# A graph network's node sums: six of nine rows split into high and low parts, in place of four

## The chip, the cores and the metric

The kernel runs on one core of a Trainium2 chip. The core has five engines that run side by side, each with its own stream of instructions in a fixed order: TensorE (PE; its weight loads are listed apart as PEld), VectorE (DVE), ScalarE (ACT), GpSimd (POOL) and SyncE (SP), which issues most transfers. Engines wait for each other through semaphores. Transfers (DMA) move data between memory and the on-chip SBUF. TensorE writes its products to PSUM. The metric is the device time of one execution in microseconds (us).

## The reference

There are four stages on 3125 nodes of 256 features: an attention layer, a mixture of eight experts with a capacity, an edge convolution over 53125 edges, and a dense mixture of eight experts. The change touches the third one:

```python
row, col = (ei[0], ei[1])
filt = jax.nn.silu(rbf @ Wf1 + bf1) @ Wf2 + bf2
msg = x[col] * filt
agg = jax.ops.segment_sum(msg, row, num_segments=x.shape[0])
h = jax.nn.silu(agg @ Wu1 + bu1) @ Wu2 + bu2
...
return x + bn
```

`agg` is a sum over edges: each node gets the sum of the messages of its edges. The result is wanted at float32 precision.

## The kernel before

**The edge stage has two passes.** The first goes through the edges in 104 chunks of 4 x 128, makes the messages on TensorE, ScalarE and VectorE, and GpSimd writes each message as a row of 258 words (256 features, its node's number, its slot) to `msg_d` in memory. The rows are sorted into 25 blocks, one for 125 nodes, each with room for 18 x 128 rows.

**The second pass, which the change touches, sums each block.** A block is read in two halves. One half is a tile `half_in` of 128 partitions with 9 rows each (`ROWS_IN`), 1161 KB. There are 50 halves. A sum over rows that belong to a node is a matrix product: VectorE builds `owner` (`half_owners`, L2019), which holds for each of the 9 rows a 128 x 125 matrix of ones and zeros, and TensorE multiplies it with the row's 256 features and adds up the results of 18 rows in one PSUM bank (`block_sum`).

TensorE has two ways for such a row. As **float32** (L1177) it is one product in the code, which the hardware runs as two recorded matrix instructions. As **float32r**, a type with fewer mantissa bits, it is split: ScalarE copies the row to float32r (`half_high_copy`, L1507, tile `half_high`), VectorE subtracts the copy from the row (`half_lows`, L2024, tile `half_low`, in the place of the row itself), and TensorE multiplies the high part (L1180) and the low part (L1181) with `owner`, one instruction each. Ones and zeros are exact in either type. Of the 9 rows the first four (`SPLIT`) are split, the other five are float32. On TensorE the float32 rows of a half come first and the split ones after them.

**What the order rests on.** Each engine takes half after half. VectorE does `owner` of half i, then the low parts of half i. ScalarE makes the high parts up to two halves ahead of the one that TensorE works on, and once a block it copies the sums to `node_sum` (L1513) and, when TensorE has transposed them (L1190), to `aggT` (L1520). There are `NB` = 5 tiles for `half_in`/`half_low` and `NH` = 3 each for `half_high` and `owner`. So SyncE issues the load of half i (L736) when TensorE has done half i-5 (`half_mm`), and VectorE and ScalarE can begin half i when TensorE has done half i-3. TensorE waits for `owner_ready` ahead of L1177 and for `half_lowered` ahead of L1180.

**Between the halves stand the node layers.** After the 7th block and then each fifth one, TensorE runs `first_layer` for five blocks, and `second_layer` two blocks later (both are recorded at L1106). ScalarE works on their results (L1450, L1457) and VectorE takes statistics (L2033). The last ones of them follow the last block. After that come a batch normalization over all nodes and the dense experts, which take the rest of the time.

Of the kernel before, what the change touches and what calls it, by code (L numbers as in the profile page):

```python
# [81 lines left out]
ROWS_IN = PER_PART // 2  # L82
NB = 5
NH = 3
SPLIT = 4
FOLD = 5
FOLDS = TILES // FOLD

# [31 lines left out]
def build(nc, A, out):  # L120
    with ExitStack() as ctx:
# [82 lines left out]
        def place(name, at, shape, dt=F32):  # L204
            return nc.alloc_sbuf_tensor_at(name, shape, dt, offset=base + 4 * at)
# [87 lines left out]
        half_low = [place(f"half_low{j}", 12688 + j * BW, [HALF, ROWS_IN, MSG_ROW], F32R) for j in range(NB)]  # L293
        half_high = [place(f"half_high{j}", 12688 + NB * BW + j * SPLIT * D, [HALF, SPLIT, D], F32R) for j in range(NH)]
        OWN = 12688 + NB * BW + NH * SPLIT * D
        owner = [place(f"owner{j}", OWN + j * (ROWS_IN * P + 3), [HALF, ROWS_IN, P], F32R) for j in range(NH)]
# [655 lines left out]
        def _(pe):  # L952
# [216 lines left out]
            def block_sum(j):  # L1169
# [3 lines left out]
                for h in range(2):  # L1173
                    i = 2 * j + h
                    pe.wait_ge(owner_ready, i + 1)
                    for r in range(SPLIT, ROWS_IN):
                        pe.matmul(bank[j % 2][0:P, 0:D], owner[i % NH][:, r, :].bitcast(F32), half_in[i % NB][:, r, 0:D], start=h == 0 and r == SPLIT, stop=False)  # L1177
                    pe.wait_ge(half_lowered, i + 1)
                    for r in range(SPLIT):
                        pe.matmul(bank[j % 2][0:P, 0:D], owner[i % NH][:, r, :], half_high[i % NH][:, r, :], start=False, stop=False)  # L1180
                        ins = pe.matmul(bank[j % 2][0:P, 0:D], owner[i % NH][:, r, :], half_low[i % NB][:, r, 0:D], start=False, stop=h == 1 and r == SPLIT - 1)  # L1181
                    ins.then_inc(half_mm, 1)
# [1015 lines left out]
```

## Time and profile before

| | us |
|---|---|
| median of 3 runs | 1816.78 |
| lowest and highest | 1814.35, 1819.56 |
| the profiled execution's own time | 1817.36 |
| its span, first to last instruction | 1815.6 |
| PE busy in the span | 1421.9 (78%) |
| DVE busy | 1163.4 (64%) |
| ACT busy | 991.6 (55%) |
| products of the second pass begin | 1091.23 |
| the last node layer of the pass begins | 1289.17 |

The profile is of one execution. Times in it count from its first instruction. The span leaves out 1.8 us of the execution's own time. A group of instructions is named by line, engine, operation and tiles; "idle before" is the time for which the engine stood still ahead of them, with what ended it. A matmul's recorded duration reaches beyond the start of the next one, since matmuls are pipelined, so the pace of a series is read from the distance of starts.

### The profile page before, as it was taken

The numbers are of one execution on the slowest core, as the hardware profiler recorded it, in microseconds if no ns is written. First come the engines' busy times: TensorE is split into PE (matmuls) and PEld (weight loads), VectorE is DVE, ScalarE is ACT, GpSimd is POOL, SyncE is SP. The second block draws the span as 40 slices with busy tenths as digits, with TensorE's granted clock in tenths as the row PEclk, the third lists the DMA queues.
The fourth block names the chain that finished last, engine by engine and source line by source line (L and its number), as shares of the span: only waits on it lengthen the run. The fifth ranks groups of instructions, "written<-read, shape, count | busy, mean of one in ns | idle before, by whom it ended". The sixth has DMA issues, their size and how long they took to land.

```text
span 1815.6 us, 34214 instructions
## 1 busy us (share of the span) xinstructions
PE 1421.9 (78%) x9211; PEld 1290.0 (71%) x9211; DVE 1163.4 (64%) x2506; ACT 991.6 (55%) x1866; POOL 635.7 (35%) x575
## 2 busy tenths in 40 slices
PE   4303229999048888888888859999779999999998
PEld 3203219998048888888888858888557799999997
DVE  5475787777637776677776758656464555555554
ACT  1212116666037777777777744444426566666664
POOL 0085342222427777777777760000100001111100
PEclk9655559999569999999999989999869999999999
DMA  6456048334346666666666649877100000000001
GB/s 176 129 189 189 26 149 277 127 122 157 112 133 197 202 196 193 201 198 197 201 198 193 198 148 401 306 287 277 49 18 1 1 19 18 18 18 18 1 0 71
DMA packets 117024, 254.61 MB, mean 140 GB/s; under 512 B 27860, under 2 KB 64462, under 8 KB 110542
## 3 DMA queue, kind: packets, MB, share of 16 engines
q1 hardware_dynamic: 88240, 189.72, 33.8%
q0 software_dynamic: 28704, 63.94, 9.6%
q8 instruction: 36, 0.59, 0.1%
q14 instruction: 44, 0.36, 0.1%
HBM read 157.00 MB, written 98.21 MB: 141 GB/s over the span
## 4 chain that ended last, share of the span: by engine, by line
PE 48%; DVE 13%; issue 8%; ACT 5%; DMA 3%; DVEq 1%; SPq 0%; POOL 0%; ACTq 0%; POOLq 0%
PE psum L566 31%; PE psum L1177 6%; DVE msgs L1996 5%; PE psum L1106 2%; DVE xws L1981 2%; ACT eh L1486 2%; PE psum L1161 1%; PE psum L1160 1%; PE psum L1181 1%; PE psum L1180 1%; DVE xn L1630 1%; ACT ends_x L1493 1%; DMA xn_d<-xn 1%; PE psum L1308 1%; DMA msg_d<-msgs 1%
## 5 line engine op out<-in xcount | busy, mean ns | idle before, releaser
L925 POOL DMA_INDIRECT msg_d<-msgs x416 | 423.2, 1017 | 170.7 <-DVE msgs L1996 127.8
L566 PE MATMUL psum<-wf2s,eh 128*128 128x256 f32 x2496 | 374.2, 286 | 100.5 <-DVE xws L1981 100.3
L566 PEld LDWEIGHTS psum<-wf2s,eh 128*128 128x128 f32 x2496 | 326.9, 191 | 121.7 <-DVE msgs L1996 94.0
L2127 DVE TENSOR_TENSOR h<-h_full,h 128x500 fp32r<-128x500 f32 (+1 forms) x224 | 152.5, 685 | 181.1 <-ACT h L1598 181.1
L1493 ACT ACTIVATE ends_x<-psum 128x256 f32<-128x256 f32 x416 | 161.8, 389 | 141.6 <-PE psum L1161 135.3
L1598 ACT ACTIVATE h_full<-psum,shf,scl 128x500 f32<-128x500 f32 (+1 forms) x224 | 163.0, 728 | 125.9 <-PE psum L566 124.4
L941 POOL CAST dw<-dw_full 128x1536 fp32r<-128x1536 f32 x8 | 13.0, 1627 | 590.4 <-PE psum L566 363.7
L1996 DVE TENSOR_TENSOR msgs<-psum,ends_x 128x256 f32<-128x256 f32 x416 | 174.6, 420 | 55.1 <-ACT ends_x L1493 54.7
L1986 DVE TENSOR_TENSOR eh<-eh_full,eh 128x512 fp32r<-128x512 f32 x208 | 144.1, 693 | 75.8 <-ACT eh L1486 62.7
L1598 ACT ACTIVATE h<-psum,shf,scl 128x500 fp32r<-128x500 f32 (+1 forms) x224 | 162.4, 725 | 0.0
L566 PEld LDWEIGHTS psum<-dw,h 128*125 128x125 f32 x1200 | 149.6, 186 | 12.7 <-DVE x_sb L2148 7.4
L566 PE MATMUL psum<-dw,h 128*125 128x256 f32 x1200 | 157.6, 283 | 1.0 <-DVE x_sb L2148 0.5
L566 PE MATMUL psum<-xTs,dw 128*128 128x500 f32 (+1 forms) x672 | 149.0, 371 | 0.0
L566 PE MATMUL psum<-h,dw 128*128 128x500 f32 (+1 forms) x672 | 145.2, 365 | 0.0
L1486 ACT ACTIVATE eh_full<-psum,eps 128x512 f32<-128x512 f32 x208 | 142.4, 685 | 3.6 <-PE psum L1144 3.4
L1486 ACT ACTIVATE eh<-psum,eps 128x512 fp32r<-128x512 f32 x208 | 143.1, 688 | 0.0
L1177 PE MATMUL psum<-half_in,owner 128*125 128x256 f32 x500 | 117.7, 382 | 19.1 <-DVE owner L2019 19.1
L566 PEld LDWEIGHTS psum<-h,dw 128*128 128x128 f32 x672 | 121.9, 188 | 15.0
L566 PEld LDWEIGHTS psum<-xTs,dw 128*128 128x128 f32 x672 | 120.0, 190 | 13.4 <-ACT h L1598 0.2
L1161 PE MATMUL psum<-xws,hot 128*128 128x256 f32 x416 | 118.3, 284 | 0.0
L1160 PE MATMUL psum<-b3s,one_row 128*128 128x256 f32 x416 | 118.0, 284 | 0.0
L1177 PEld LDWEIGHTS psum<-half_in,owner 128*125 128x125 f32 x500 | 91.4, 189 | 31.7 <-issue 19.3
(247 smaller groups left out, 2558.1 us busy)
## 6 DMA issues: line engine op xcount, KB each, us to landing
half_in<-msg_d SPq DMA_DIRECT2D x50, 1161.0 KB
drow<-in_dst SPq DMA_DIRECT2D x104, 256.0 KB
w_full<-in_w SPq DMA_DIRECT2D x16, 1024.0 KB, 5.8
xw<-xn_d SPq DMA_DIRECT2D x208, 64.0 KB
msg_d<-zeros SPq DMA_DIRECT2D x25, 387.0 KB, 10.7
att3s<-att_high_d SPq DMA_DIRECT2D x208, 40.0 KB
msg_d<-msgs POOLq DMA_INDIRECT x416
rbf_full<-in_rbf_t SPq DMA_DIRECT2D x5, 832.0 KB, 17.8
```

The costliest lines, as they stand in the source:

```text
L566: ins = pe.matmul(dst, l[i], r[j], start=first and at == 0, stop=last and at == n - 1)
L925: pool.indirect_dma_start(msg_d, bass.IndirectOffsetOnAxis(ap=msgs[b][:, t, D + 1:MSG_ROW].bitcast(I32), axis=0), msgs[b][:, t, :], None, ...
L1106: ins = pe.matmul(bank[at + o][:, 0:hi - lo], w[:, k, o * HALF:(o + 1) * HALF], src[:, k, lo:hi], start=k == 0, stop=k == KD - 1)
L1160: pe.matmul(bank[t][:, 0:D], one_row[:], b3s[:], start=False, stop=True)
L1161: pe.matmul(bank[t][:, D:2 * D], hot[b][:, ts], xws[b][:], start=True, stop=True).then_inc(pair_mm, 1)
L1177: pe.matmul(bank[j % 2][0:P, 0:D], owner[i % NH][:, r, :].bitcast(F32), half_in[i % NB][:, r, 0:D], start=h == 0 and r == SPLIT, stop=False)
L1486: act.activation(dst[:, :, a * PART:(a + 1) * PART], src, ACT.Silu, bias=eps1[:, 2:3]).then_inc(hid_act, 1)
L1493: act.activation(ends_x[:, t, :], bank[t][:, D:2 * D], ACT.Copy).then_inc(ends_copied, 1)
L1598: act.activation(out_, bank[2 * layer + o][:, off:off + m], ACT.Relu, bias=bias, scale=scale).then_inc(done, 1)
L1986: dve.tensor_tensor(eh2[b][1][:, :, at], eh_full[:, :, at], eh2[b][0][:, :, at].bitcast(F32), ALU.subtract).then_inc(hid_low, 1)
L1996: dve.tensor_tensor(msgs[b][:, t, 0:D], bank[t][:, 0:D], ends_x[:, t, :], ALU.mult).then_inc(msg_ready, 1)
L2127: dve.tensor_tensor(dst[1][:, o, 0:m], h_full[layer][o][:, 0:m], dst[0][:, o, 0:m].bitcast(F32), ALU.subtract).then_inc(low, 1)
```

## The change

`SPLIT` goes from 4 to 6. With it six of the nine rows of each half are split and three stay float32. The high copy and the low subtraction cover 1536 elements in a partition instead of 1024. The three `half_high` tiles become larger and `owner` lies further up in SBUF. No instruction is added on ScalarE or VectorE, and SyncE's and GpSimd's streams are the same.

```diff
 NB = 5
 NH = 3
-SPLIT = 4
+SPLIT = 6
```

On TensorE, at the seam of the first and the second half of the pass (`half_high_167` and `half_low_162` belong to the first, the others to the second), as a piece of the difference:

```order
 L1180 MATMUL psum<-half_high_167,owner_170 125x256
 L1181 MATMUL psum<-half_low_162,owner_170 125x256
-L1177 MATMUL psum<-half_in_158,owner_171 125x256 x5
+L1180 MATMUL psum<-half_high_167,owner_170 125x256
+L1181 MATMUL psum<-half_low_162,owner_170 125x256
+L1180 MATMUL psum<-half_high_167,owner_170 125x256
+L1181 MATMUL psum<-half_low_162,owner_170 125x256
+L1177 MATMUL psum<-half_in_158,owner_171 125x256 x3
 L1180 MATMUL psum<-half_high_168,owner_171 125x256
 L1181 MATMUL psum<-half_low_163,owner_171 125x256
```

Each half loses two products of L1177 and gets two more pairs of L1180 and L1181.

On VectorE, the start of the pass, behind the addition of the nodes (L2027), before:

```order
639 L2027 TENSOR_TENSOR x_sb<-x_sb,xn 125x6400
640 L2019 TENSOR_TENSOR owner_170<-half_in_157,node_no 128x1125
641 L2024 TENSOR_TENSOR half_low_162<-half_in_157,half_high_167 128x4x256
642 L2019 TENSOR_TENSOR owner_171<-half_in_158,node_no 128x1125
643 L2024 TENSOR_TENSOR half_low_163<-half_in_158,half_high_168 128x4x256
```

And now:

```order
639 L2027 TENSOR_TENSOR x_sb<-x_sb,xn 125x6400
640 L2019 TENSOR_TENSOR owner_170<-half_in_157,node_no 128x1125
641 L2024 TENSOR_TENSOR half_low_162<-half_in_157,half_high_167 128x6x256
642 L2019 TENSOR_TENSOR owner_171<-half_in_158,node_no 128x1125
643 L2024 TENSOR_TENSOR half_low_163<-half_in_158,half_high_168 128x6x256
```

The order is the same; the subtraction of each half is half as long again (`4x256` has become `6x256`).

## Rows read from the trace of the kernel before

**Rows 1.** Busy time by stretch of the edge pass; columns stand in the first line

```profile
core 0: us, PE busy (x) PEld busy (x) DVE busy (x) ACT busy (x) POOL busy (x), PEclk, DMA share, GB/s
1087.00:1110.00 23.00, 18.77 (x99) 16.74 (x100) 17.27 (x14) 8.46 (x10) 0.00 (x0) 0.84 1.01 425
1110.00:1150.00 40.00, 40.00 (x229) 35.41 (x228) 28.56 (x23) 18.49 (x28) 0.00 (x0) 1.00 0.91 344
...
1230.00:1270.00 40.00, 40.00 (x217) 34.38 (x216) 26.63 (x24) 17.36 (x28) 0.00 (x0) 1.00 0.80 289
```

**Rows 2.** Waits of TensorE, 1080 to 1300: us in total, times, longest

```profile
PE psum L1177 <- DVE owner L2019: 19.1, 1, 19.1
PE psum L1106 <- ACT uT L1450: 0.6, 1, 0.6
```

**Rows 3.** Chain that ended last, in order of time: start, us, what

```profile
1096.08 2.16 PE psum L1177 x10
1099.18 2.16 PE psum L1177 x10
1102.30 2.16 PE psum L1177 x10
1105.62 2.16 PE psum L1177 x10
...
1134.49 2.16 PE psum L1177 x10
1137.82 4.30 PE psum L1106 x16
1142.12 2.16 PE psum L1177 x10
```

**Rows 4.** TensorE timeline, float32r products of one half: start, us

```profile
1184.99 0.28 PE L1181 MATMUL psum<-half_low,owner 128*125 128x256 f32 x1
...
1185.70 0.28 PE L1181 MATMUL psum<-half_low,owner 128*125 128x256 f32 x1
```

**Rows 5.** Groups by line: op, shapes, xcount | busy us, mean ns | idle before

```profile
L1177 PE MATMUL psum<-half_in,owner 128*125 128x256 f32 x500 | 117.7, 382 | 19.1 <-DVE owner L2019 19.1
L2019 DVE TENSOR_TENSOR owner<-half_in,node_no 128x1125 fp32r<-128x1125 f32 x50 | 66.5, 1331 | 34.9 <-DMA half_in<-msg_d 20.9 <-PE psum L1181 14.0
L2024 DVE TENSOR_TENSOR half_low<-half_in,half_high 128x1024 fp32r<-128x1024 f32 x50 | 61.1, 1221 | 20.0 <-ACT half_high L1507 20.0
L1507 ACT ACTIVATE half_high<-half_in 128x1024 fp32r<-128x1024 f32 x50 | 52.8, 1057 | 70.1 <-DMA half_in<-msg_d 43.5 <-PE psum L1181 26.6
```

**Rows 6.** The same view, whole span: copies and subtractions of 1664 elements

```profile
L1352 ACT ACTIVATE rbf_high<-rbf_full 128x1664 fp32r<-128x1664 f32 x5 | 7.5, 1577 | 0.0
...
L1766 DVE TENSOR_TENSOR rbf_low<-rbf_full,rbf_high 128x1664 fp32r<-128x1664 f32 x5 | 9.1, 1873 | 0.0
```

**Rows 7.** Timeline where the pass starts, TensorE's L1180 and L1181 left out

```profile
1084.35 27.84 SPq L736 DMA_DIRECT2D half_in<-msg_d  x11
...
1089.75 1.33 DVE L2019 TENSOR_TENSOR owner<-half_in,node_no 128x1125 fp32r<-128x1125 f32 x1 [9.99 <-DMA half_in<-msg_d]
...
1091.23 3.90 PE L1177 MATMUL psum<-half_in,owner 128*125 128x256 f32 x10 [19.08 <-DVE owner L2019]
...
1106.64 1.33 DVE L2019 TENSOR_TENSOR owner<-half_in,node_no 128x1125 fp32r<-128x1125 f32 x1 [0.47 <-DMA half_in<-msg_d]
...
1110.66 1.33 DVE L2019 TENSOR_TENSOR owner<-half_in,node_no 128x1125 fp32r<-128x1125 f32 x1 [1.55 <-DMA half_in<-msg_d]
```

**Rows 8.** VectorE timeline, behind a node layer

```profile
1160.16 1.32 DVE L2019 TENSOR_TENSOR owner<-half_in,node_no 128x1125 fp32r<-128x1125 f32 x1
1161.39 1.22 DVE L2024 TENSOR_TENSOR half_low<-half_in,half_high 128x1024 fp32r<-128x1024 f32 x1
1162.53 1.32 DVE L2019 TENSOR_TENSOR owner<-half_in,node_no 128x1125 fp32r<-128x1125 f32 x1
```

**Rows 9.** Transfers in a later stretch: last two columns are DMA share, GB/s

```profile
1110.00:1137.00 27.00, 27.00 (x162) 24.54 (x161) 21.35 (x18) 12.15 (x17) 0.00 (x0) 1.00 0.98 382
```

## The prediction

> **What bounds the kernel now.** I read the second edge pass from the outside in. The table of stretches [rows 1] gives the state of the engines: from 1110 on TensorE is busy for the whole of each stretch at a granted clock of 1.00 (the 2.4 GHz level), while VectorE is busy for 26.6 to 28.6 us of 40, ScalarE for 17.4 to 18.5 and the transfers for 0.80 to 0.91. The waits say the same from the other side [rows 2]: TensorE waits 19.1 us once, for the first `owner` of the pass, and never again for a tile of a half; the longest of its other waits is 0.6 us. The chain that ended last runs through TensorE's products here [rows 3]. So the pass costs what TensorE's instructions cost, until the last node layer, and the batch normalization behind it needs that layer's result. What TensorE saves here comes off the end, as long as nothing else takes over.
>
> The chain also gives the pace. The ten recorded instructions of five float32 rows take 2.16 us, 0.432 us a row, and the halves follow each other by 3.10 us inside a block (1096.08 to 1099.18) and by 3.32 us over its end (1102.30 to 1105.62), where the two transposes stand. What remains of the 3.10 us for eight float32r products is 0.94 us, 0.118 us each. The timeline agrees: six steps of L1180 and L1181 from 1184.99 to 1185.70 are 0.71 us, again 0.118 each [rows 4]. Their recorded duration of 0.28 us overlaps with the next and isn't the price.
>
> **TensorE.** Two rows in each half leave the float32 way and take the split one: 2 x 0.432 = 0.864 us go, 4 x 0.118 = 0.472 us come, which saves 0.392 us a half. The new pace is 3.10 - 0.39 = 2.71 us inside a block, 2.93 over its end, 2.82 in the mean. The saving for 50 halves is 19.6 us. The first half runs partly at the lower clock, where five rows took 3.90 us [rows 7]; two fewer float32 rows are worth no less there, so I keep the same 0.39.
>
> The Trainium skill ("TensorE: Matmul & The Clock Gate", "Back-to-back issue gap") puts the distance of matmuls at the columns over 2.4 GHz plus 2.5 ns, which is 109 ns for 256 columns; with that the saving would be 50 x (0.864 - 0.436) = 21.4 us. The trace says 0.118, and the sum goes by the trace.
>
> **ScalarE.** The copy grows from 1024 to 1536 elements. The trace has this copy at 1024 (1.057 us, [rows 5]) and one at 1664 (1.577 us, [rows 6]). In between lies 1.057 + 512/640 x 0.520 = 1.47 us. ScalarE gets 0.42 us x 50 = 21 us more work, but it stood idle 70.1 us ahead of these copies. At 1.47 plus about half of a `node_sum` and of an `aggT` copy a half (0.4 us together) it needs 1.9 of 2.82 us. It is covered.
>
> **VectorE.** The subtraction grows from 1.221 us [rows 5] toward the 1.873 us of 1664 elements [rows 6]: 1.22 + 0.8 x 0.65 = 1.74 us. How fast VectorE can go is seen where it has a backlog, behind a node layer [rows 8]: `owner` to subtraction 1.23 us, subtraction to next `owner` 1.14 us, 2.37 us a half; the starts lie closer than the durations of 1.33 and 1.22 add up to. With 0.52 more it is 2.89 us, against TensorE's 2.82. **This is the edge's new limit for short runs**: VectorE becomes the slower of the two by 0.07 us a half. If each instruction instead cost its whole duration, it would be 1.33 + 1.74 = 3.07 us.
>
> Over the whole pass that doesn't bind: per five blocks TensorE has ten halves and two node layers of 4.30 us [rows 3], 28.2 + 8.6 = 36.8 us, and VectorE, which was busy for 26.6 us in a stretch of 40 with about ten halves [rows 1], comes to 26.6 + 10 x 0.52 = 31.8 us. What counts is the stretch between two node layers, in which VectorE may lag only by what it is ahead. While the first layer runs, ScalarE prepares halves 14 and 15 and then works on the layer's results, so the copy of half 16 comes only behind them. Counted from the layer's end (1142.12, [rows 3]), VectorE delivers half 16 at about +0.5 + 1.47 + 1.74 = +3.7 us and then one each 2.9 us, while TensorE wants the low parts of half 16 at 2 x 2.82 + 1.3 (three float32 rows first) = +6.9 us. A lead of 3 us against a loss of 0.07 to 0.25 us a half over four or six halves: no wait.
>
> **The first 14 halves** have no layer among them and no lead at the start. Here the three chains run almost level. TensorE by its own pace: its first node layer stood at 1137.8 [rows 3], so now 1137.8 - 14 x 0.39 = 1132.3. VectorE: from 1089.75, the first subtraction behind ScalarE's copy (0.2 us late), 14 x 2.89 = 40.5, ends 1130.4, and TensorE needs the last twelve products (1.4 us) and the transposes (0.2) after that: 1132.0. At 3.07 a half it would be 1134.5, so the cost lies between nothing and 2.4 us. **Transfers**: the first ones landed 2.8 us apart, from 1089.75 to 1106.64 six steps [rows 7], at 425 GB/s [rows 1]. That is 1161 KB (1.189 MB) at the full rate. The seventh step was 4.0 us, and from 1110 to 1137 they ran at 382 GB/s [rows 9], 3.11 us for one, perhaps only because each is issued when TensorE frees a tile. If 2.8 us holds for the last seven of the 14, they keep up with 2.82; at 3.11 us they would fall back 7 x 0.29 = 2.0 us. These transfers are issued five halves ahead, and an earlier end of a half issues them earlier. The two costs overlap, as VectorE can't lag behind data that isn't there: 0 to 2.4 us together, of which I take 1 us, between the pace with a backlog, to which the rows of VectorE are nearest, and the whole durations.
>
> **The sum.** -19.6 + 1 = -18.6 us. Against the profiled execution, 1817.4 (1815.6 span and 1.8 outside it), that is 1798.8. It lies 0.6 us above the median; on the median of the runs, 1816.8, I come to **1798.2 us**.
>
> **Rivals.** *VectorE takes over.* Were the semaphore waits between the copy, the subtraction and `owner` to show in each half, at some 0.3 us (VectorE stood idle for 0.47 us ahead of an `owner` in [rows 7], there for a transfer), VectorE's pace would be 3.07 + 0.3 = 3.4 us. The first 14 halves would give up 14 x 0.55 = 7.7 us and the later stretches nothing to 3 us, so 1806 to 1809. For it: its stream alternates between tiles of two other engines, and each handover takes some time. Against it: [rows 8] show none with a backlog.
>
> *The transfers are bound from the start.* Before, TensorE's pace of 3.21 us asked for 370 GB/s, now it asks for 422. If the rate of 382 GB/s is a ceiling once writes and reads are mixed, only the first 14 halves feel it, since each node layer lets five tiles fill: 14 x (3.11 - 2.82) = 4.1 us given back, 1802. The 23 us at 425 GB/s speak against it. The Trainium skill ("DMA: Bandwidth & Descriptors", "Where 436 GB/s comes from") says that loads from memory are held to about 358 GB/s by the memory's side; by that a half takes 3.3 us, the first 14 gain nothing and the time would be about 1804. By that rule the trace disagrees, since it shows 425.
>
> *Slower than before.* If TensorE now waits for the low parts inside each half, its granted clock can fall back to the 1.2 GHz level, as it stood at the start of the pass after 19.1 us of idleness (0.84 in the mean of that stretch, [rows 1]). A half costs 5 x 0.78 us for float32 rows there against 5 x 0.43, so 1.8 times: 2.3 us more at the new pace. From eight halves at that level on, the saving is gone; if all of the first 14 ran so, 14 x 2.3 = 32 us lost, 1830. The waits that I work out are tenths of a microsecond, so it is improbable.
>
> *No change.* It would take a later stage that waits for something else than this pass. GpSimd's cast of the dense weights waits for a load that is itself issued when TensorE ends the last node layer, so I find none.
>
> **Chances.** Full or nearly full saving 0.82, VectorE's pace 0.08, transfers as a ceiling 0.05 (this includes the skill's rule), no change 0.02, slower 0.03. The first three are all faster by over 0.3% (below 1811.3), which is about what a measurement of this kernel can tell from no change. Faster 0.95, same 0.02, slower 0.03. The range reaches down to the saving by the lower bounds (19.6 us, no give-back) less 2 us for the scatter of the runs, 1794.5, and up past the ceiling of the transfers to 1804.5.
>
> **What would show it.** Right: L1177 with 300 recorded instructions and L1180 and L1181 with 300 each; halves 2.71 and 2.93 us apart behind the first node layer; L2024 at 1.74 us, L1507 at 1.47; `first_layer` first at about 1132 to 1134 instead of 1137.8; the last layer some 19 us earlier, at about 1270.5; the rest of the trace shifted by as much. New waits of PE L1180 on DVE L2024 would show the give-back, and how much of it; more than 3 us of them would make the forecast wrong, and a granted clock below 1.00 between 1110 and 1270 would make it wrong with the other sign.

## The result, and the profile after

The changed kernel takes 1797.16 us (median of 4 runs, 1796.46 to 1798.14), against 1816.72 us for the kernel before (4 runs): a ratio of 0.9892, 95% interval 0.9875 to 0.9909, or 19.6 us less. The forecast was 1798.2 us, between 1794.5 and 1804.5.

The stretches of the pass, to be set beside [rows 1] and [rows 9] (the second row is a stretch that ends at the first node layer, which now comes earlier):

```profile
core 0: us, PE busy (x) PEld busy (x) DVE busy (x) ACT busy (x) POOL busy (x), PEclk, DMA share, GB/s
1087.00:1110.00 23.00, 20.00 (x115) 18.48 (x116) 21.06 (x15) 11.86 (x11) 0.00 (x0) 0.81 1.01 425
1110.00:1132.00 22.00, 22.00 (x150) 20.65 (x149) 21.81 (x16) 13.65 (x17) 0.00 (x0) 1.00 1.01 422
```

TensorE is still busy throughout, but it isn't alone any more. VectorE is busy for 21.81 of 22 us, and the transfers run at 422 GB/s where the kernel before had 382.

The groups by line that answer to [rows 5], with that of L1180:

```profile
L2024 DVE TENSOR_TENSOR half_low<-half_in,half_high 128x1536 fp32r<-128x1536 f32 x50 | 87.6, 1753 | 12.3 <-ACT half_high L1507 12.3
L1180 PE MATMUL psum<-half_high,owner 128*125 128x256 f32 x300 | 84.0, 316 | 0.0
L1177 PE MATMUL psum<-half_in,owner 128*125 128x256 f32 x300 | 74.6, 385 | 20.3 <-DVE owner L2019 20.3
L1507 ACT ACTIVATE half_high<-half_in 128x1536 fp32r<-128x1536 f32 x50 | 74.3, 1486 | 54.7 <-DMA half_in<-msg_d 42.3 <-PE psum L1181 12.4
L2019 DVE TENSOR_TENSOR owner<-half_in,node_no 128x1125 fp32r<-128x1125 f32 x50 | 66.2, 1325 | 11.5 <-DMA half_in<-msg_d 11.5
```

200 recorded instructions of L1177 are gone and 100 of L1180 have come. The copy takes 1.486 us (1.47 forecast) and the subtraction 1.753 (1.74). The idle time ahead of L1180 is 0.0: in this trace TensorE waits for no low part. The chain that ended last, in order of time (start, us, what), beside [rows 3]:

```profile
1098.41 1.30 PE psum L1177 x6
1101.13 1.30 PE psum L1177 x6
1104.07 1.30 PE psum L1177 x6
...
1129.41 1.30 PE psum L1177 x6
1132.35 4.30 PE psum L1106 x16
...
1269.80 4.58 PE psum L1106 x16
```

The halves stand 2.72 us apart inside a block (1098.41 to 1101.13) and 2.94 over its end, where I had worked out 2.71 and 2.93. The last pair of node layers begins at 1269.80, 19.4 us earlier than before.

The start of the whole pass moves by some us from one execution to another, and so does the time behind it: from the last node layer to the end of the span it is 526.4 us in the trace before (1815.6 - 1289.17) and 526.5 in the one after, but 531.3 in a later trace of the same changed kernel. To compare two kernels I therefore measure **the pass**: from the start of the first `owner` to the first product of the last pair of node layers. That is 1289.17 - 1089.75 = 199.42 us before and 1269.80 - 1088.52 = 181.28 us after, 18.1 us less. I split it at the first node layer: the first 14 halves, 48.07 and 43.83 us, and the later part, 151.35 and 137.45 us. Of the 19.4 us by which the last pair of node layers comes earlier, 1.2 us stand ahead of the pass (1089.75 against 1088.52) and aren't the change's.

### The profile page after: what moved, and what is told of

The parts are those of the page before. It is cut to its first block, busy times and chain, and to the rows that moved or that the text cites. A ratio compares the mean times of both kernels' runs of the same rounds, so it can differ in the third digit from the quotient of the medians.

```text
span 1796.3 us, 34214 instructions
## 1 busy us (share of the span) xinstructions
PE 1404.9 (78%) x9211; PEld 1279.4 (71%) x9211; DVE 1188.1 (66%) x2506; ACT 1011.5 (56%) x1866; POOL 637.8 (36%) x575
## 4 chain that ended last, share of the span: by engine, by line
PE 56%; DVE 18%; issue 9%; ACT 5%; DMA 5%; POOL 4%; SPq 1%; DVEq 1%; ACTq 0%; POOLq 0%
PE psum L566 37%; DVE msgs L1996 5%; PE psum L1177 4%; PE psum L1106 2%; DVE xws L1981 2%; PE psum L1181 2%; PE psum L1180 2%; POOL tsrc L845 2%; POOL tdst L844 2%; DVE xn L1630 1%; PE psum L1161 1%; DVE runs L1755 1%; PE psum L1160 1%; ACT eh_full L1486 1%; DVE stats L1619 1%
## 5 line engine op out<-in xcount | busy, mean ns | idle before, releaser
L1144 PE MATMUL psum<-att3s,w3s 84*128 84x256 f32 x416 | 84.5, 286 | 37.4 <-DVE b3s L1922 37.4
L858 POOL DMA_INDIRECT y_d<-yrow,y_row x32 | 50.8, 1588 | 154.9 <-DVE yrow L1867 139.0
```

What stands on the lines that cost most here:

```text
L1144: ins = pe.matmul(hidden_bank(b, a)[:, k * PART:(k + 1) * PART], w3s[:, k * HALF:(k + 1) * HALF], att3s[b][:, a * PART:(a + 1) * PART], st ...
```

## The experiments

Each ran beside the kernel before on one chip. "Pass", "first 14" and "later" are the stretches just named, each from one trace; two traces of the changed kernel differ by 0.1 us in each (for the first 14 that is chance, as e9 shows below). In e3 and e11 two rows of each half are missing from the sums.

| kernel | ratio to before | 95% interval | first 14 | later | pass |
|---|---|---|---|---|---|
| before | 1 | | 48.07 | 151.35 | 199.42 |
| the change, 6 rows | 0.9892 | 0.9875 to 0.9909 | 43.83 | 137.45 | 181.28 |
| e9, the same again | 0.9886 | 0.9870 to 0.9903 | 43.72 | 137.44 | 181.16 |
| e1, 5 rows | 0.9944 | 0.9923 to 0.9965 | 46.66 | 144.32 | 190.98 |
| e2, 7 rows | 0.9875 | 0.9854 to 0.9896 | 47.22 | 130.64 | 177.86 |
| e3, TensorE's part alone | 0.9889 | 0.9870 to 0.9908 | 42.5 | 137.9 | 180.38 |
| e4, 6 rows, clock | 0.9894 | 0.9871 to 0.9917 | 43.59 | 137.45 | 181.04 |
| e5, 4 rows, clock | 0.9976 | 0.9962 to 0.9991 | 46.49 | 151.33 | 197.82 |
| e11, TensorE's part, clock | 0.9891 | 0.9874 to 0.9907 | 42.1 | 138.0 | 180.05 |
| e6, 6 rows, GpSimd takes 2, clock | 0.9921 | 0.9902 to 0.9941 | 50.49 | 137.38 | 187.87 |
| e7, 8 rows, GpSimd takes 3 | 1.0092 | 1.0075 to 1.0110 | 61.9 | 159.3 | 221.26 |
| e8, 9 rows, GpSimd takes 4 | 1.0288 | 1.0271 to 1.0305 | 72.0 | 180.1 | 252.10 |
| **e10, 6 rows, then 7** | **0.9854** | 0.9838 to 0.9871 | 43.70 | 130.75 | 174.45 |
| e12, 6 rows, then 8 | 0.9892 | 0.9875 to 0.9908 | 43.98 | 136.31 | 180.29 |

**How the saving grows with the rows: e1 and e2.** The theory was that TensorE's products alone set the time up to six rows, and that VectorE takes over at seven. The rival was that something else already bounded the changed kernel.

```diff
-SPLIT = 6
+SPLIT = 5
```

> SPLIT is 5: one row of each half moved in place of two. If TensorE's products alone set the pass, the saving is half that of the change: one float32 row of 0.43 us goes and two products of 0.118 us come, 0.196 us a half, 9.8 us in 50 halves, so about 1807 us. If instead VectorE or the transfers had bounded part of the pass in the changed kernel, the first row moved would be worth more than the second: under 1805.

e1 took 1807.93 us, its pass 190.98. The first row moved saves 199.42 - 190.98 = 8.4 us of the pass, the second 9.7, against the 50 x 0.196 = 9.8 us of the theory. Behind the first node layer the first row is worth 7.0 us (36 x 0.195, as the theory has it). What is missing, 1.3 us, is missing in the first 14 halves, and 1.2 of it in the first half alone: that one took 5.68 us where the kernel before has 4.68, and should have become 0.2 us shorter. TensorE's granted clock stood at 0.50 (the 1.2 GHz level) for 6.0 us from the first product in e1, and for 3.1 us in the trace before. TensorE waits for no low part in e1. So the missing part is the clock's; e4, e5 and e11 below look at it.

```diff
-SPLIT = 6
+SPLIT = 7
```

> SPLIT is 7. By TensorE's products alone another 9.8 us would go: 1787.4. My theory is that VectorE takes over here: with 1.75 us for 1536 elements and 1.05 ns more for each further element, its pace with a backlog becomes 2.91 + 0.27 = 3.18 us a half against TensorE's 2.63. The first 14 halves then take 14 x 3.18 from 1088.5 plus the last 14 products and end at about 1135 in place of 1132 (3 us lost); behind the node layers, where VectorE stood idle for some 5 us in five blocks, about 1 us per five blocks is still gained. In sum 1793 to 1800, no gain beyond the change. New waits of PE L1180 on DVE L2024 of 15 us and more in total.

e2 took 1796.5 us, inside the range of 1793 to 1800. Its ratio can't be told from that of the change, but its pass is 3.4 us shorter, and it has two opposite parts. The first 14 halves take 3.4 us more than with six rows; the later part takes 6.8 us less, 0.19 us a half: the full worth of a row on TensorE. VectorE's timeline of e2 in the later part shows why it can keep up there:

```profile
1202.96 1.32 DVE L2019 TENSOR_TENSOR owner<-half_in,node_no 128x1125 fp32r<-128x1125 f32 x1
1204.20 2.02 DVE L2024 TENSOR_TENSOR half_low<-half_in,half_high 128x1792 fp32r<-128x1792 f32 x1
1206.13 1.32 DVE L2019 TENSOR_TENSOR owner<-half_in,node_no 128x1125 fp32r<-128x1125 f32 x1
...
1209.31 1.33 DVE L2019 TENSOR_TENSOR owner<-half_in,node_no 128x1125 fp32r<-128x1125 f32 x1
```

Its pace is 3.17 us a half (1202.96 to 1206.13), 3.18 expected, and it goes on through the node layer of 1208. Ten halves of it are 31.8 us, and TensorE needs 35.0 us for ten halves and two layers. Two of my expectations missed. I expected a gain of about 1 us for five blocks in the later part; it was 1.9. And I expected waits of PE L1180 of 15 us or more; they came to 2.9 us for the products and 8.7 us for the weight loads, which stop earlier (e2's waits: us in total, times, longest):

```profile
PE psum L1180 <- DVE half_low L2024: 2.9, 10, 0.4
PEld psum L1180 <- DVE half_low L2024: 8.7, 15, 1.0
```

**Does the longer work of ScalarE and VectorE cost anything? e3.**

```diff
-SPLIT = 6
+SPLIT = 4
+TAKEN = 6
...
-                    for r in range(SPLIT, ROWS_IN):
+                    for r in range(TAKEN, ROWS_IN):
...
-                    for r in range(SPLIT):
-                        pe.matmul(..., half_high[i % NH][:, r, :], ...)
+                    for r in range(TAKEN):
+                        q = r % SPLIT
+                        pe.matmul(..., half_high[i % NH][:, q, :], ...)
```

> TensorE runs the instructions of the changed kernel (three float32 rows, twelve float32r products a half), but ScalarE and VectorE prepare only four rows as before, and TensorE reads the parts of rows 0 and 1 again in place of rows 4 and 5, whose features are left out of the sums. That takes away the growth of the copy (0.42 us) and of the subtraction (0.53 us) and leaves the rest. If both are hidden beside TensorE, the time is that of the change, 1797.2 within 0.8. If VectorE's pace of 2.91 us cost something in the first 14 halves, up to 2 us less: 1795. PE L1180 should wait for VectorE nowhere in either.

e3 took 1798.17 us, a ratio of 0.9889 against 0.9892. The pass is 0.9 us shorter: 1.3 us less in the first 14 halves, 0.4 us more later. So the growth on the two other engines, 21 us of ScalarE's and 27 us of VectorE's time in all, costs at most about 1 us of the pass. But e3's low clock ended earlier (after 2.8 us; its first half took 4.19 us in place of 5.26 and its second 2.72 in place of 3.00), and that alone makes the 1.3 us. The fair partner of e3 is e9, the changed kernel with the clock as early as in e3; they are compared below.

**The clock at the start of the pass: e4, e5 and e11.** In the changed kernel the first half took longer than before (5.26 us against 4.68) instead of less. TensorE's timeline of the changed kernel shows its products 0.21 us apart:

```profile
1089.99 2.89 PE L1177 MATMUL psum<-half_in,owner 128*125 128x256 f32 x6 [20.31 <-DVE owner L2019]
...
1093.11 0.41 PE L1180 MATMUL psum<-half_high,owner 128*125 128x256 f32 x1
1093.33 0.41 PE L1181 MATMUL psum<-half_low,owner 128*125 128x256 f32 x1
...
1095.25 0.63 PE L1177 MATMUL psum<-half_in,owner 128*125 128x256 f32 x1
```

That is the 1.2 GHz level (0.118 us at 2.4 GHz), behind 20.3 us of idleness, and it outlasts the whole half: the granted clock stands at 0.50 for 5.8 us from the first product, and the second half still takes 3.00 us. In the trace before it stood there for 3.1 us and rose inside the first half. e4 keeps TensorE at work until the half arrives.

```diff
                 pe.wait_ge(msg_ready, W_TILES)
+                for _ in range(80):
+                    pe.matmul(bank[7][:, 0:128], ident[:], ident[:], start=True, stop=True)
                 for j in range(TILES + 1):
```

> The changed kernel, with 80 float32 products of the unit matrix with itself into an unused PSUM bank while TensorE waits for the first half of the pass (20.3 us of idleness). In the changed kernel the first half took 5.26 us (1089.99 to 1095.25) against 2.72 for a later one, at the granted clock of 0.5 for most of it. Theory: that is the clock and nothing else, and the missing 1.5 us of the saving lie there. Then the first half takes about 2.8 us, or until its low parts are ready, the granted clock is 1.00 from the start, and the time is 2 to 2.5 us lower: 1794.9. Rival: the first half is long because it waits for the first low parts, or VectorE's lack of a lead then makes the second to fourteenth half wait: no gain, 1797.

The granted clock is 1.00 from the start and the first half takes 3.45 us, but the pass is only 0.24 us shorter. The expected gain of 2 us isn't there; the rival was right. TensorE now waits for low parts: its weight loads nine times, 3.7 us in all, and its products twice, both in the first 14 halves (TensorE's timeline of e4):

```profile
1093.03 0.38 PE L1181 MATMUL psum<-half_high,owner 128*125 128x256 f32 x1 [0.38 <-DVE half_low L2027]
1108.12 0.38 PE L1181 MATMUL psum<-half_high,owner 128*125 128x256 f32 x1 [0.39 <-DVE half_low L2027]
```

e5 does the same to the kernel before, in which VectorE has time to spare.

```diff
-SPLIT = 6
+SPLIT = 4
```

(ahead of it stand the 80 products of e4.)

> The kernel before (four rows split) with the 80 products ahead of the pass. With 4 split rows VectorE's pace is 2.37 us against TensorE's 3.21, so it can't be the limit. If the low clock of the first half is a real cost that only VectorE's level pace hid in the run of the changed kernel with these products (which gained 0.2 us in the pass), the first half drops from 4.68 to about 3.1 us here and the pass, from the first owner to the last node layer, from 199.4 to 197.9 us; the time some 1.5 us under the one of before. If the products ahead of the pass don't help for another reason, the pass stays at 199.4.

The pass is 197.82 us, 1.6 us shorter than the 199.42 before, as expected; the ratio of 0.9976 (0.9962 to 0.9991) is clear of 1 as well. It stands for some 4 us (at least 1.6 by the interval), of which the pass explains 1.6; where the rest comes from is open. So the low clock does cost, and in the changed kernel VectorE takes its place. e11 takes both away: TensorE's part alone (e3) with the 80 products.

```diff
-SPLIT = 6
+SPLIT = 4
+TAKEN = 6
...
                 pe.wait_ge(msg_ready, W_TILES)
+                for _ in range(80):
+                    pe.matmul(bank[7][:, 0:128], ident[:], ident[:], start=True, stop=True)
```

> As the run with TensorE's part alone (rows 4 and 5 of each half left out of the sums, VectorE and ScalarE prepare four rows), with the 80 products ahead of the pass, so that neither VectorE nor the clock holds the first 14 halves. If VectorE was what ate the gain of the clock in the changed kernel (it gained 0.2 us there), the first node layer now stands 41.3 to 42.5 us after the first owner, against 43.8, and the pass is 179 to 180 us. If the transfers at 2.8 us a half are level with it, little changes: 43 us or more, with waits of PE L1177 for owner.

The first node layer stands 42.1 us after the first `owner`, in place of 43.8, inside what I expected, and the pass of 180.05 us is at the upper end of it. The third chain, the transfers, now shows in the first six halves (e11's chain that ended last, then two rows of VectorE's timeline):

```profile
1092.84 10.44 DMA half_in<-msg_d
1103.30 1.34 DVE owner L2024
1104.68 1.56 PE psum L1179 x6
```

```profile
1108.94 1.33 DVE L2024 TENSOR_TENSOR owner<-half_in,node_no 128x1125 fp32r<-128x1125 f32 x1 [0.39 <-DMA half_in<-msg_d]
...
1111.73 1.33 DVE L2024 TENSOR_TENSOR owner<-half_in,node_no 128x1125 fp32r<-128x1125 f32 x1 [0.32 <-DMA half_in<-msg_d]
```

Every `owner` now waits for its half, most of them 0.3 to 0.4 us, and they stand 2.8 us apart, with the transfers at 422 to 424 GB/s. The sixth half comes 3.68 us after the fifth, and TensorE waits 0.6 us for it (1104.68), the only wait for an `owner` that the profile lists behind the first. From the seventh half on TensorE runs at its own pace again, 2.72 and 2.93 us a half. So transfers and TensorE together make the 42.1 us. TensorE alone at the full clock would need about 41.0 us, an estimate from e3 (42.5 us without such a wait, less the 1.5 us by which its first half is longer than 2.72).

e9 is the changed kernel once more. Its low clock ended by itself after 2.9 us instead of 5.8 (first half 4.22 us), and still the first 14 halves took 43.72 us, because TensorE now waited for low parts (e9's waits of the weight loads, then a piece of its chain that ended last):

```profile
PEld psum L1180 <- DVE half_low L2024: 1.7, 4, 0.8
```

```profile
1098.96 9.64 DMA half_in<-msg_d
1108.63 1.50 ACT half_high L1507
1110.16 1.77 DVE half_low L2024
1111.97 0.38 PE psum L1180
```

The wait begins at a half that lands late. ScalarE's copies, which begin when a half is there, stand 2.8 us apart up to 1104.34, and the next one begins at 1108.63, though the transfers ran at 409 to 432 GB/s all the while. The traces of before, the change and e1 to e12, GpSimd's three apart, all have such a longer step, of 3.7 to 4.3 us: behind the fifth half where the 80 products stand ahead of the pass, behind the seventh where they don't. Why it comes, no run shows. VectorE at 2.91 us a half can't make up for it against TensorE's 2.82. e3, with the same clock (2.8 us) and VectorE at four rows, can: it has such a step too (4.10 us), TensorE waits for nothing, and its first 14 halves take 42.5 us. So the longer copy and subtraction cost 1.2 us (43.72 less 42.5) where the clock rises early. Where it rises late, as in the first trace of the change, TensorE is late by that itself and nothing waits. That the two traces agree within 0.1 us is chance.

> The changed kernel once more, beside the next ones on one chip: ratio to the kernel before 0.989, pass from the first owner to the last node layer 181.3 us, within 0.7.

**Can GpSimd take work from VectorE? e6, e7 and e8.** GpSimd is idle in this pass. In these kernels it does the subtraction for the last rows of each half, and TensorE waits for both.

```diff
-SPLIT = 6
+SPLIT = 8
+OWN_ROWS = 5
...
+                for i in range(2 * TILES):
+                    pool.wait_ge(half_highs, i + 1)
+                    pool.tensor_tensor(half_low[i % NB][:, OWN_ROWS:SPLIT, 0:D], half_in[i % NB][:, OWN_ROWS:SPLIT, 0:D],
+                                       half_high[i % NH][:, OWN_ROWS:SPLIT, :].bitcast(F32), ALU.subtract).then_inc(rest_lowered, 1)
...
+                    pe.wait_ge(rest_lowered, i + 1)
```

(e7; e6 has `SPLIT` 6 and `OWN_ROWS` 4 and the 80 products; e8 has 9 and 5.)

> The changed kernel with the 80 products, and GpSimd, idle in this pass, subtracts two of the six rows, so that VectorE has four as before. Theory of the level chains: the first half takes 3 us instead of 5.26 and nothing waits for VectorE any more; then the transfers at 2.8 us a half are the next limit, the first node layer stands about 41.5 to 42.5 us after the first owner instead of 43.8, and the pass is 1.5 to 2.3 us shorter than the changed kernel's 181.3. Rival: VectorE and GpSimd slow each other, or two rows take GpSimd over 2.8 us a half: the pass is longer than 181.3, with waits for GpSimd.

> SPLIT is 8 (one float32 row left); VectorE subtracts five of the rows, GpSimd three. TensorE's work falls to 0.43 + 16 x 0.119 = 2.33 us a half, 2.44 with the transposes. The pass by TensorE alone would be 181.3 - 50 x 0.39 = 161.8 us from the first owner to the last node layer. VectorE at five rows has a pace of 2.65, transfers 2.8: in the first 14 halves the transfers set the pace (no gain there, 0 to 1 us), in the 36 later ones 0.3 to 0.39 us each are gained: the pass is 168 to 171 us, the time 10 to 13 us under the changed kernel: 1784 to 1787. Rival: GpSimd's three rows (768 elements; its 1536 elements of L943 took 3.44 us, so about 1.8 us) slow VectorE beside it or are slower than 2.8: no gain or a loss, up to 1810.

> SPLIT is 9, no float32 row; VectorE subtracts five rows, GpSimd four. TensorE 18 x 0.119 = 2.14 us a half, 2.25 with the transposes. Transfers (2.8), VectorE (2.65) and ScalarE (2304 elements, about 2.15 + 0.4) are all slower than TensorE, so the pass is set by them between the node layers; behind each layer five tiles are ready. Between five blocks of 28 us transfers and TensorE's 22.5 + 8.6 = 31.1: the later part gains another 0.1 us a half over eight rows. The pass is 165 to 169 us, the time 1781 to 1787. Rival: ScalarE, whose copies come behind the layer's results, now holds VectorE and TensorE up behind each layer: no better than eight rows.

All three came out slower than I expected. e6 took 1805.89 us with a pass 6.6 us longer than the change, all of it in the first 14 halves; its later part takes 137.4 us as in the change. e7 took 1838.87 us and e8 1873.41 us, both slower than the kernel before, and e7 far beyond the 1810 of its rival. For e8 the rival had named ScalarE; the trace names GpSimd first, which ended 47.3 of TensorE's 89.0 us of idleness ahead of L1187. In e8 the granted clock was 0.85 in the mean of the pass, so a part of its loss can be the clock's. VectorE and GpSimd in e6, one timeline of each:

```profile
1099.60 2.31 DVE L2029 TENSOR_TENSOR owner<-half_in,node_no 128x1125 fp32r<-128x1125 f32 x1
1101.84 1.21 DVE L2034 TENSOR_TENSOR half_low<-half_in,half_high 128x1024 fp32r<-128x1024 f32 x1
1102.97 2.31 DVE L2029 TENSOR_TENSOR owner<-half_in,node_no 128x1125 fp32r<-128x1125 f32 x1
1105.21 2.20 DVE L2034 TENSOR_TENSOR half_low<-half_in,half_high 128x1024 fp32r<-128x1024 f32 x1
```

```profile
1099.14 1.59 POOL L940 TENSOR_TENSOR half_low<-half_in,half_high 128x512 fp32r<-128x512 f32 x1 [0.54 <-ACT half_high L1517]
1101.93 2.17 POOL L940 TENSOR_TENSOR half_low<-half_in,half_high 128x512 fp32r<-128x512 f32 x1 [1.20 <-ACT half_high L1517]
1104.74 1.59 POOL L940 TENSOR_TENSOR half_low<-half_in,half_high 128x512 fp32r<-128x512 f32 x1 [0.65 <-ACT half_high L1517]
```

An instruction of VectorE that finds one of GpSimd's running takes 2.2 to 2.3 us in place of 1.2 to 1.3; one that doesn't (1101.84) takes its usual time, and then GpSimd's takes 2.17 in place of 1.59. VectorE's instruction waits for GpSimd's: GpSimd's keeps its 1.59 us, and VectorE's ends 1.1 to 1.2 us behind the end of GpSimd's (1101.91 behind 1100.73, 1107.41 behind 1106.33). The other way round the trace is less clear, as GpSimd's takes only 0.6 us more beside a VectorE instruction of 1.21 us. The Trainium skill says this ("SBUF — State Buffer", "SBUF: two separate sides": the pair of ports that the two engines share is a lock, held for the whole instruction, also against a VectorE operation with two SBUF inputs). By that rule the trace agrees for VectorE, and for GpSimd in part. VectorE's busy time for 50 halves in e6 is 88.8 + 87.6 = 176.4 us, more than the 153.8 us it had with all six rows of its own.

**Where a seventh row pays: e10 and e12.** e2's two parts suggest six rows where VectorE has no layer to catch up behind, and seven after that.

```diff
-SPLIT = 6
+SPLIT = 7
+FIRST = 14
...
+def split_rows(i):
+    return SPLIT if i >= FIRST else 6
```

(The copy, the subtraction and TensorE's loops of half i take `split_rows(i)` in place of `SPLIT`.)

> Six rows split in the first 14 halves, seven in the 36 behind the first node layer. With seven rows throughout, the first 14 halves took 3.4 us more than the changed kernel (waits for VectorE), and the rest, from the first node layer to the last, 130.6 us in place of 137.5. If these two parts are independent, the pass is 43.8 + 130.6 = 174.4 us, 6.9 less than the changed kernel, and the time 1790 where the changed kernel has 1797: a ratio of 0.9855. Rival: the slack of VectorE behind the first layer came from its long lag in the first 14 halves; then the pass is 176 or more.

e10 took 1792.77 us where e9, the changed kernel on the same chip, took 1799.15; its pass is 174.45 us, with 174.4 expected. The two parts add up without a loss, and it is the fastest of all that ran. The two intervals touch at 0.987, and the runs of the two don't overlap (at most 1795.03, at least 1796.80).

```diff
-SPLIT = 7
+SPLIT = 8
```

(in e10)

> Six rows in the first 14 halves, eight behind the first node layer. TensorE alone would need 10 x 0.196 = 2 us less than with seven rows in five blocks, 33.0 for 35.0. VectorE's pace is 2.91 + 2 x 0.27 = 3.45, so ten halves are 34.5, and with the statistics and the wait for the layer's results 37.5 to 39: it takes over behind the node layers too. The pass is 182 to 190 us, slower than with seven rows and not under the changed kernel. Rival: VectorE uses the time of the node layers fully, 36 us in five blocks, 178.

The pass is 180.29 us, 1.7 us under the lower end of what I expected, a miss, and not as good as the rival's 178. Five blocks take 37.0 us where e10 has 35.0 and TensorE alone would want 33. VectorE is the bound of the later part here, by e12's waits (none of them lies in the first 14 halves):

```profile
PE psum L1186 <- DVE half_low L2030: 8.9, 13, 0.9
PEld psum L1186 <- DVE half_low L2030: 15.0, 16, 1.3
```

## Why the prediction was right

**TensorE's price.** 0.432 us for a float32 row and 0.118 us for a float32r product gave 0.392 us a half. The later part, 36 halves, became 151.35 - 137.45 = 13.9 us shorter, 0.386 a half. e1 and e2 give 0.19 us for each further row there. The Trainium skill's distance of 109 ns ("TensorE: Matmul & The Clock Gate", "Back-to-back issue gap") would have made it 0.43. I had misread the section: it gives that formula for a product by itself, and for a stream of weight loads and products, as here, about 81 ns at 128 columns and 131 ns at 512. The measured 118 ns at 256 lies between these two.

**The chain.** That TensorE's products set the time was the main step. e1 and e2 show it by the size, row by row in the later part, and e3 from the other side: with TensorE's part alone the time is nearly the same. Against the forecast saving of 18.6 us stand 18.1 us in the pass; that the medians differ by 19.6 has 1.5 us more in it than the pass shows.

**ScalarE and VectorE.** Their prices, interpolated between two sizes, were within 0.02 us. VectorE's pace, worked out as 2.89 us from the distance of starts and not from the durations, is 2.91 in VectorE's timeline after:

```profile
1097.51 1.32 DVE L2019 TENSOR_TENSOR owner<-half_in,node_no 128x1125 fp32r<-128x1125 f32 x1
...
1100.42 1.32 DVE L2019 TENSOR_TENSOR owner<-half_in,node_no 128x1125 fp32r<-128x1125 f32 x1
```

With the durations, 3.07 us, the first 14 halves of e9 would have taken some 2 us more (14 x 0.16, an estimate).

**The first 14 halves.** I gave back 1 us there. TensorE's old 48.07 less 14 x 0.392 is 42.6; the trace has 43.83, so 1.2 us came back. The size was right; the reason, in that trace, was not the one I gave. I said that VectorE would make TensorE wait, and kept the saving of the first half at 0.39 us, as two fewer float32 rows are worth no less at the low clock. That holds only if the clock rises at the same moment, and it doesn't: it stood at 0.50 for 3.1 us in the trace before, and for 5.8 and 2.9 us in two traces of the same changed kernel. In the first of them the first half became 0.6 us longer and the second took 3.00 us in place of 2.72, and nothing waited for VectorE. That makes the whole 1.2 us. In e9 the cause was mine: with a clock like that of before, e3 saves 5.6 us (14 x 0.392 is 5.5) and e9 4.4, so VectorE's slower pace gives back 1.2 us. With the chains so level, each one alone costs about what I took. That the trace of the change came out at 1.2 us is luck as far as the cause goes.

**Slips in the sums.** From 1132.3 to 1134.5 are 2.2 us, not 2.4. The rivals' 1806 to 1809 and 1802 are counted from the forecast, which already gives back 1 us; from the full saving they are 1805 to 1808 and 1801. The lower bound of the range by its own words is 1795.2, not 1794.5. None of them moves the forecast.

**The transfers.** They ran at 422 GB/s up to the first node layer. The 382 of [rows 9] was what TensorE's pace asked for, and no ceiling. That rival is refuted by the trace after. The Trainium skill's limit of about 358 GB/s for loads from memory ("DMA: Bandwidth & Descriptors", "Where 436 GB/s comes from") doesn't hold for these loads on this single core: by that rule the trace disagrees. The same section also names 425 GB/s as measured for 16 MB, and with that it agrees. What I had not seen in the step of 4.0 us [rows 7] is that it comes back: at 409 to 432 GB/s one half of the first nine still lands late.

**The rivals on the slow side.** The granted clock stayed at 1.00 from 1096 to 1270, in which TensorE was busy for 173.3 of 174 us. The later stages moved with the pass.

## What to carry to other kernels

Work moved from a bounding engine to idle ones pays in full up to the point where the helper's pace, read from the distance of its starts under a backlog, meets the bound's own, and that point differs between stretches: where the bounding engine also has other work in between, the helper may be slower than it for a while. So choose such a split for each stretch (here six rows, then seven) and not once for the loop. An engine that is idle is no spare capacity if its instructions hold up those of the loaded one: GpSimd's subtractions did that to VectorE here.

## What I had not expected of the hardware

VectorE with two tensor inputs waits for a GpSimd instruction with two: 2.3 us for a 1.3 us instruction. The low clock at the start of the pass lasted 2.9 us in one execution of the changed kernel and 5.8 us in another. An 18 us stretch of unit-matrix products before the pass holds the clock at 1.00, and is worth 1.6 us where nothing else is level with it. The same kernel's time behind the pass differed by 5 us between two executions (526.5 and 531.3 us); I didn't look for the cause.
